# Attention block on eight cores: changes to the start, to the normalisation of the second image, and to the last products

### Which function is being tuned?

```python
def _L0_conv_ref(x, gn_scale, gn_bias, wq, bq, wk, bk, wv, bv, wo, bo):
    # x: (16, 256, 32, 32) f32; 8 groups, 8 heads of 32 channels, N = 1024 positions
    xn = _group_norm(x, gn_scale, gn_bias).reshape(B, Cc, N)
    q = jnp.einsum('oc,bcn->bon', wq, xn) + bq[None, :, None]
    ...                                   # k and v likewise
    attn = jnp.einsum('bhcn,bhcm->bhnm', q, k) * (1.0 / jnp.sqrt(jnp.float32(d)))
    attn = jax.nn.softmax(attn, axis=-1)
    out = jnp.einsum('bhnm,bhcm->bhcn', attn, v).reshape(B, Cc, N)
    out = jnp.einsum('oc,bcn->bon', wo, out) + bo[None, :, None]
    return x + out.reshape(B, Cc, H, W)
```

### What was edited?

The host lays the weights out so that each partition's row is contiguous, and the query and key weights are loaded, rounded and split by halves of their output channels, those of the first group first. Statistics are taken tile by tile. `mean` averages the means of the first half of x (a pivot) and is issued after three of the four statistics; `var` takes the deviations from the pivot and their squares in one product, and VectorE corrects for the pivot. Gain and offset are formed from one operation per tile. The first query and key projections are interleaved by tile. Three warm-up products ahead of `mean` and one ahead of the first projection go. The value job (2, 1) takes the place of `bias` in the prologue, and `bias` moves to step 1. The bound of step 13 is drained in VectorE's step 13 in place of 14; the splits of the second x move to steps 16 and 17, the roundings to 11, 13, 15 and 16, and GpSimd's additions of the third section wait for them. In the last products the terms of the first output tile come together.

```diff
     (6, ("mean",)), (7, ("var",)), (0, ("q", 0, 0, 1)), (1, ("k", 0, 0, 1)), (4, ("k", 1, 0, 1)),
     (2, ("norm", "q", 0, 0, 1)), (5, ("q", 1, 0, 1)), (3, ("norm", "k", 0, 0, 1)), (2, ("norm", "k", 1, 0, 1)),
     (3, ("norm", "q", 1, 0, 1)), (6, ("v", 0, 1)), (7, ("bound", 0, 1)), (7, ("v", 1, 1)),
-    (6, ("bias",)),
+    (6, ("v", 2, 1)),
 ]
 
 PROLOGUE_DRAINS = [
     ("mean",), ("var",), ("q", 0, 0, 1), ("k", 0, 0, 1), ("norm", "q", 0, 0, 1), ("norm", "k", 0, 0, 1),
     ("norm", "k", 1, 0, 1), ("norm", "q", 1, 0, 1), ("bound", 0, 1), ("k", 1, 0, 1), ("q", 1, 0, 1),
-    ("bias",),
 ]
 
 FIRST_JOBS = [
-    (1, 6, ("v", 2, 0)), (2, 7, ("v", 3, 0)), (3, 6, ("q", 0, 1, 0)),
+    (1, 7, ("bias",)), (2, 7, ("v", 3, 0)), (3, 6, ("q", 0, 1, 0)),
     (3, 7, ("mean",)), (4, 7, ("var",)), (5, 6, ("k", 1, 1, 0)), (6, 7, ("norm", "q", 0, 1, 0)),
...
-STATS_STEPS, AGGREGATE_STEP, RSTD_STEP, GAINS_STEP, X_STEPS = (1, 1, 2, 2), 3, 5, 6, (11, 13, 16, 17)
-
-
-BOUND_LINKS = 5
+STATS_STEPS, AGGREGATE_STEP, RSTD_STEP, GAINS_STEP, X_STEPS = (1, 1, 2, 2), 3, 5, 6, (11, 13, 15, 16)
+
+X_SPLIT_STEPS = (16, 16, 17, 17)
+
+
+WEIGHTS = [("q", 0), ("k", 0), "v", ("q", 1), ("k", 1)]
+
+
+EARLY_DRAINS = [("bound", 1, 0)], []
+
+
+BOUND_LINKS, GN_LINKS = 5, 2 * CT + 2
...
-    return 2 + sum(j[0] == "v" for i in range(bd.b) for _, _, j in JOBS[i]) + \
+    return 3 + sum(j[0] == "v" for i in range(bd.b) for _, _, j in JOBS[i]) + \
...
-            for n, w in (("q", wqT), ("k", wkT), ("v", wvT), ("o", woT)):
-                sp.dma_start(raw[n], w.rearrange("(t p) o -> p t o", p=P)).then_inc(w_loaded[n], 16)
+            for piece, w in ((("q", 0), wqT[0]), (("k", 0), wkT[0]), ("v", wvT), (("q", 1), wqT[1]), (("k", 1), wkT[1]),
+                             ("o", woT)):
+                sp.dma_start(raw[piece].rearrange("p t o -> p (t o)"), w).then_inc(w_loaded[piece], 16)
...
+                            if s // MB == X_SPLIT_STEPS[0] // MB and not bd.last:
+                                pool.wait_ge(x_split, len(CHUNKS) * (bd.b + 2))
                             nc.gpsimd.tensor_tensor(acc_g[:, hs, :], probs[:, (T - 1) % RING, hs, :],
                                                     probs[:, T % RING, hs, :], ALU.add).then_inc(added_g, 1)
...
+            for piece in WEIGHTS[3:]:
+                round_weight(piece)
             copy_values(Before, ("v", 0, 1), Before.number(("v", 0, 1)) - 1)
             round_weight("o")
...
-                    if T == 0:
-                        copy_values(Before, ("v", 1, 1), Before.number(("v", 1, 1)) - 1)
+                    if T < 2:
+                        copy_values(Before, ("v", T + 1, 1), Before.number(("v", T + 1, 1)) - 1)
...
             def statistics(b, i):
 
-                h, t = CHUNKS[i]
+                t, h = i // NH, i % NH
...
-                nc.vector.tensor_tensor(gn[:, GAIN, :], gn[:, RSTD, :], vec[:, GN_SCALE, :], ALU.mult)\
-                    .then_inc(gn_link, 1)
-                dve.wait_ge(gn_link, 1 + (CT + 3) * b + CT + 2)
-                nc.vector.tensor_tensor(gn[:, TMP, :], gn[:, MEAN, :], gn[:, GAIN, :], ALU.mult).then_inc(gn_link, 1)
-                dve.wait_ge(gn_link, 1 + (CT + 3) * (b + 1))
-                nc.vector.tensor_tensor(gn[:, OFFSET, :], vec[:, GN_BIAS, :], gn[:, TMP, :], ALU.subtract)\
-                    .then_inc(offset_ready, 1)
+                dve.wait_ge(gn_link, 1 + GN_LINKS * (b + 1))
+                for t in range(CT):
+                    nc.vector.scalar_tensor_tensor(out=gn[:, OFFSET, t:t + 1], in0=gn[:, TMP, t:t + 1],
+                                                   scalar=gn[:, RSTD, t:t + 1], in1=vec[:, GN_BIAS, t:t + 1],
+                                                   op0=ALU.mult, op1=ALU.add).then_inc(offset_ready, 1)
+                    if t == 0:
+                        nc.vector.tensor_tensor(gn[:, GAIN, :], gn[:, RSTD, :], vec[:, GN_SCALE, :], ALU.mult)\
+                            .then_inc(gain_ready, 1)
...
                 elif job[0] == "mean":
+                    dve.wait_ge(gn_link, 1 + GN_LINKS * (bd.b + 1) + CT)
                     nc.vector.tensor_tensor(gn[:, DEV, :], mv[:, :, 0], bank[:, 0:CT], ALU.subtract).then_inc(gn_link, 1)
-                    dve.wait_ge(gn_link, 1 + (CT + 3) * (bd.b + 1) + CT + 1)
+                    dve.wait_ge(gn_link, 1 + GN_LINKS * (bd.b + 1) + CT + 1)
                     for t in range(CT):
                         deviation_t = gn[:, DEV, t:t + 1]
                         nc.vector.scalar_tensor_tensor(out=gn[:, SPREAD, t:t + 1], in0=deviation_t, scalar=deviation_t,
@@ -748,7 +776,23 @@
                                                        op1=ALU.add).then_inc(spread_ready, 1)
                     nc.vector.tensor_copy(gn[:, MEAN, :], bank[:, 0:CT]).then_inc(job_drained, 1)
                 elif job[0] == "var":
-                    nc.vector.tensor_scalar(gn[:, VAR, :], bank[:, 0:CT], EPS, None, ALU.add).then_inc(job_drained, 1)
+                    links = 1 + GN_LINKS * (bd.b + 1) + CT + 1
+                    for t in range(CT):
+                        nc.vector.tensor_scalar(gn[:, TMP, t:t + 1], bank[:, t:t + 1], bank[:, t:t + 1], None, ALU.mult)\
+                            .then_inc(gn_link, 1)
+                    dve.wait_ge(gn_link, links + CT)
+                    nc.vector.scalar_tensor_tensor(out=gn[:, VAR, :], in0=bank[:, CT:2 * CT], scalar=EPS,
+                                                   in1=gn[:, TMP, :], op0=ALU.add, op1=ALU.subtract)\
+                        .then_inc(var_ready, 1)
+                    dve.wait_ge(job_drained, bd.drained(("mean",)))
+                    nc.vector.tensor_tensor(gn[:, DEV, :], gn[:, MEAN, :], bank[:, 0:CT], ALU.add)\
+                        .then_inc(job_drained, 1)
+                    dve.wait_ge(job_drained, bd.drained(job))
+                    dve.wait_ge(var_ready, bd.b + 2)
+                    dve.wait_ge(vec_loaded, 16)
+                    nc.vector.scalar_tensor_tensor(out=gn[:, TMP, :], in0=gn[:, DEV, :], scalar=-1.0,
+                                                   in1=vec[:, GN_SCALE, :], op0=ALU.mult, op1=ALU.mult)\
+                        .then_inc(gn_link, 1)
...
-                if job == ("mean",):
-                    split_weight("q")
-                elif job == ("var",):
-                    split_weight("k")
-                    dve.wait_ge(vec_loaded, 16)
+                if job == ("var",):
+                    for piece in WEIGHTS[:2]:
+                        split_weight(piece)
...
-                        if job[0] != "v" and job not in LAST_RESIDUALS[bd.b]:
+                        if job[0] != "v" and job not in LAST_RESIDUALS[bd.b] and job not in EARLY_DRAINS[bd.b]:
                             drain(bd, job, p)
                         if job[0] == "sums":
                             normalize_output(SECTIONS * bd.b + job[1] - 1)
+                    for p, job in bd.at(s):
+                        if job in EARLY_DRAINS[bd.b]:
+                            drain(bd, job, p)
...
-                        if s - 1 in X_STEPS:
-                            scale_x(bd.b + 1, X_STEPS.index(s - 1))
-                            split_x(bd.b + 1, X_STEPS.index(s - 1))
+                        for i in range(len(CHUNKS)):
+                            if s == X_SPLIT_STEPS[i]:
+                                scale_x(bd.b + 1, i)
+                                split_x(bd.b + 1, i)
...
+            def first_products(p):
+
+                parts_of = [(kind, wh[kind], wl[kind], banks[BANK[p + i]]) for i, kind in enumerate("qk")]
+                for i in range(len(parts_of)):
+                    bank_free(p + i)
+                done = {}
+
+                def product(i, a, c, t):
+                    kind, high, low, bank = parts_of[i]
+                    if a == 0 and c == 0:
+                        pe.wait_ge(weights_rounded, WEIGHTS.index((kind, 0)) + 1)
+                        pe.wait_ge(x_rounded, t + 1)
+                    elif a == 1:
+                        pe.wait_ge(weights_split, WEIGHTS.index((kind, 0)) + 1)
+                    else:
+                        pe.wait_ge(x_split, t + 1)
+                    done[i] = done.get(i, 0) + 1
+                    return nc.tensor.matmul(bank[:, :], (high, low)[a][:, t, 0:P], (xh, xl)[c][:, t, 0:HALF],
+                                            start=done[i] == 1, stop=done[i] == len(SPLIT_TERMS) * CT)
+
+                for i in range(2):
+                    product(i, 0, 0, 0)
+                    product(i, 1, 0, 0)
+                product(0, 0, 0, 1)
+                product(0, 1, 0, 1)
+                product(0, 0, 1, 0)
+                product(1, 0, 0, 1)
+                product(0, 0, 1, 1).then_inc(job_filled, 1)
+                product(1, 1, 0, 1)
+                product(1, 0, 1, 0)
+                product(1, 0, 1, 1).then_inc(job_filled, 1)
...
+                        for i in range(1, 3):
```

(81 more changed lines are left out.)

7 lines of the change are left out of this document (2 added, 5 removed).

### What does the profiler show before the change?

How to read it: one execution, slowest core, us unless ns; L and a number is a source line. 1 busy time by engine, 2 the same in 40 slices (tenths; PEclk the granted TensorE clock), 3 DMA queues, 4 the chain that set the end, 5 groups by cost and what they waited for, 6 DMA issues and landing times.

```text
span 219.5 us, 3350 instructions; the slowest of 8 cores (216.7 to 219.5 us)
## 1 busy us (share of the span) xinstructions
PE 206.3 (94%) x1234; PEld 108.7 (50%) x1234; DVE 170.3 (78%) x217; ACT 165.5 (75%) x182; POOL 58.2 (27%) x30
## 2 busy tenths in 40 slices
PE   2799999999998999989999999999999999999991
PEld 2577866555323535546655455554554334345340
DVE  2586554898799999993999399988997599298662
ACT  2256596999899779986888879995779599676700
POOL 8517744130800080005200260008000800440000
PEclk9999999999999999999999999999999999999999
DMA  7924550333400032323000043330020200000022
GB/s 140 342 97 174 213 191 3 143 145 136 153 1 0 3 143 96 145 83 113 0 4 0 0 148 143 145 143 3 0 99 35 61 3 1 0 0 3 32 63 96
DMA packets 10260, 18.12 MB, mean 83 GB/s; under 512 B 1280, under 2 KB 2304, under 8 KB 10240
## 3 DMA queue, kind: packets, MB, share of 16 engines
q1 hardware_dynamic: 9808, 17.33, 22.6%
q10 hardware_dynamic: 432, 0.53, 0.7%
HBM read 3.18 MB, written 2.10 MB: 24 GB/s over the span
## 4 chain that ended last, share of the span: by engine, by line
PE 48%; DVE 7%; ACT 5%; issue 5%; DVEq 0%; ACTq 0%
PE st L995 17%; PE po L1008 15%; PE pj L836 6%; ACT probs L554 5%; PE pj L901 3%; PE pj L935 3%; DVE acc_v L767 2%; DVE xl L620 1%; PE po L901 1%; PE pj L1067 1%; DVE scaled L611 1%; DVE part_l L721 1%; DVE scratch L685 1%; DVE xs L708 0%; PE pj L995 0%
## 5 line engine op out<-in xcount | busy, mean ns | idle before, releaser
L554 ACT ACTIVATE probs<-st,neg_bound 128x1024 f32<-128x1024 f32 x124 | 131.8, 1117 | 27.1 <-PE st L995 24.2
L767 DVE TENSOR_TENSOR acc_v<-acc_v,probs 128x2048 f32<-128x2048 f32 x34 | 77.8, 2288 | 2.9 <-ACT probs L554 1.1
L995 PE MATMUL st<-qs,ks 128*128 128x512 f32 x244 | 75.6, 422 | 1.6 <-ACT probs L554 1.3
L448 POOL TENSOR_TENSOR acc_g<-probs 128x1024 f32<-128x1024 f32 x16 | 38.3, 2417 | 118.3 <-ACT probs L554 118.3
L1008 PE MATMUL po<-probs,v 128*32 128x512 f32 x512 | 63.4, 600 | 0.0
L995 PEld LDWEIGHTS st<-qs,ks 128*128 128x128 f32 x244 | 40.2, 188 | 41.5 <-ACT probs L554 30.5
L1008 PEld LDWEIGHTS po<-probs,v 128*32 128x32 f32 x512 | 12.5, 108 | 29.0 <-issue 27.5
L767 DVE TENSOR_TENSOR acc_v<-acc_g,probs 128x2048 f32<-128x2048 f32 x8 | 18.3, 2284 | 2.9 <-POOL acc_g L448 2.9
L721 DVE SCALAR_TENSOR_TENSOR part_l<-pj,vec,part_h 128x512 fp32r<-128x512 f32 x12 | 9.0, 746 | 7.3 <-ACT part_h L467 7.3
L685 DVE STREAM_TRANSPOSE scratch<-pj 128x512 f32<-128x512 f32 x7 | 5.0, 713 | 11.5 <-PE pj L901 11.5
L1016 PE MATMUL st<-group_mean 128*128 128x128 f32 x26 | 7.6, 455 | 5.7 <-DMA xs<-x 5.4
(11 more groups left out here) (147 smaller groups left out, 208.5 us busy)
## 6 DMA issues: line engine op xcount, KB each, us to landing
qs<-part_h SPq DMA_DIRECT2D x16, 256.0 KB, 2.5
ks<-part_h SPq DMA_DIRECT2D x12, 256.0 KB, 2.5
qs<-part_l SPq DMA_DIRECT2D x8, 256.0 KB, 2.5
ks<-part_l SPq DMA_DIRECT2D x6, 256.0 KB, 2.5
out<-xs SPq DMA_DIRECT2D x3, 512.0 KB, 4.3
xs<-x SPq DMA_DIRECT2D x1, 1024.0 KB, 7.5
ks<-oh SPq DMA_DIRECT2D x4, 256.0 KB, 2.5
xs<-x SPq DMA_DIRECT2D x2, 256.0 KB, 4.6
```

The source lines that it names most:

```text
L448: nc.gpsimd.tensor_tensor(acc_g[:, hs, :], probs[:, (T - 1) % RING, hs, :], probs[:, T % RING, hs, :], ALU.add).then_inc(added_g, 1)
L554: nc.scalar.activation(probs[:, T % RING, 2 * h:2 * h + 2, :], score_pairs[pair_of_scores(2 * T + h)], ACT.Exp, bias=neg_bound[:, g:g + 1] ...
L767: nc.vector.tensor_tensor(acc_v[:, :, :], before[:, :, :], probs[:, T % RING, :, :], ALU.add).then_inc(added_v, 1)
L995: ins = nc.tensor.matmul(score_pairs[pair_of_scores(k)][:, j, :], ks[:, g, 2 * e + j, P * m:P * m + P], qs[:, g, 2 * e + j, HALF * h:HALF ...
```

### How long did it take before?

| what | value |
|---|---|
| time, median of 3 runs | 221.13 us |
| the profiled execution: its own time, and the span of its slowest core | 221.29 us, 219.5 us |
| TensorE matmul busy | 206.3 us (94%) |
| VectorE busy | 170.3 us (78%) |
| ScalarE busy | 165.5 us (75%) |
| GpSimd busy | 58.2 us (27%) |
| chain that ended last, share of TensorE | 48% |
| last group of stores issued | 215.41 us |

### What was predicted before the run?

TensorE was taken to hardly pause between about 27 us and the last products, so earlier starts and removed waits count. Start 1.1, value job 0.2, middle 0.6 and end 0.2 sum to 2.1 us: 219.0 us, range 217.6 to 220.5.

### Faster or slower?

Change in run time: -0.51%.

The changed kernel takes 220.09 us (median of 4 runs, 219.98 to 220.24), the kernel before 221.12 us in the same comparison: a ratio of 0.9949, 95% interval 0.9932 to 0.9967. That is 1.03 us less; 219.0 us had been forecast.

A forecast was written before the change was run, and what follows sets the result against it.

The forecast's parts named there:

- the start: Normalisation of the first x, up to its rounding at 13.28 us: claimed a net gain of 1.1 us.
- the end: Last residuals: the first can start about 0.2 us earlier than 214.64 us, the second follows; claimed 0.2 us.
- The statistic that leaves the path: First x: VectorE begins three statistics at 7.17 us; one, 0.63 us, was to leave the path.
- the earlier mean product: First normalisation: the mean product no longer waits for the last statistic and the aggregation, worth about 0.6 us.
- the correction: Correction for the pivot, ahead of the power in the first normalisation: a cost, giving back about 0.35 us.
- The shorter gain and offset: Ahead of the rounding of x at 13.28 us: claimed to save about 0.2 us.
- the sum: All gains over the kernel: 1.1 + 0.2 + 0.6 + 0.2 = 2.1 us, giving 219.0 us.
- The value job in place of the bias: Job order on TensorE: claimed to fill a pause of TensorE, 0.2 us.
- The middle: Scores at 71.55 us and splits of the second x: early bound and splits apart from GpSimd, net 0.6 us.
- the first splits may hold the projection that reads them: Caution in the middle: the first two splits may hold TensorE for about as long as was won.
- fewer warm-up products would keep TensorE at its slow pace: First projections: some fifteen more products at the slow pace, about 3 us, giving 222.0 us; chance 5%.

### Why was the prediction right in direction and too large in size?

The main cause of the outcome: the change made the normalisation of the first image 1.54 us shorter (rounding of x at 11.97 us in place of 13.51, medians of the cores), and 1.1 us of it was lost again before the second pair of exponentials (step 1), because TensorE stood 0.96 to 1.37 us waiting for the stacked keys (the projection's results, which six transfers in a row copy to where the scores read them), which it had never waited for before. Two things made the keys late. The changed number and timing of instructions brought an instruction fetch into the stacking transfers, whose last one then landed 3.4 to 3.7 us after its issue in place of 2.6; with nothing changed but 24 waits that always hold on VectorE and on ScalarE, the fetch came before the transfers, they took 2.6 to 2.7 us again, the way from the rounding of x to the second pair was as long as before the change (15.88 us, and 15.97), and the kernel took 0.9913 of the time of the kernel before, in place of 0.9949. And the interleaving finished the first query part about 0.8 us later after the rounding of x, and its stacking is issued ahead of the keys' on one queue; with the old order of these twelve products alone put back the same way took 16.34 us in place of 17.06, and the kernel 219.31 us in place of 220.09 us (0.9925, 95% interval 0.9895 to 0.9955, which overlaps 0.9932 to 0.9967: this part is shown by the events and not by the time). The two are not additive shares: TensorE waits for the later of its own work and the keys, and either remedy takes 0.9 to 1.0 us of the same median wait of 1.26 us. What is kept beyond the start is 0.45 us from the turn to the third section and 0.2 us at the end.

Point by point:

- The start was to gain 1.1 us at the rounding of x: it gained 1.54 us. The statistic that leaves the path, the earlier mean product and the correction were to bring 0.9 us together ahead of the power and brought 0.97 us. The shorter gain and offset, sized at 0.2 us, brought 0.34 us (0.36 us from the end of the power to the rounding of x, in place of 0.70, medians). The other 0.3 us was in no term of the sum: the power itself took 0.71 us on seven of the eight cores, where it had taken 1.01 us on six; why was not tested.
- The step that failed is that this net gain was carried whole to the end of the sum. What lies between the rounding of x and the first scores was taken as unchanged, though the diff reorders the first projections, and the transfers that stack their results were not in the sum. There 1.2 us was lost (the first scores came 0.35 us earlier than before, the rounding 1.54 us), and 0.1 us of it came back by the second pair.
- The fetch was in no term either. The Trainium skill, "Runtime: NRT & Kernel Launch", section "Instruction fetch mechanics", has it that an engine's sequencer fetches its instructions through a DMA queue of its own while it executes, at a cost that is mostly hidden. The trace agrees on the queue; the cost was not hidden here: the transfers beside it landed up to 1.1 us late.
- The value job in place of the bias was to fill a pause of TensorE, for 0.2 us. It does the reverse as long as TensorE starts its scores late: the second pair of exponentials comes 4.50 us after the first scores, and with the old job order alone put back 3.96 us (medians; the cores agree within 0.03 us), and it came 0.59 us earlier. The time did not show it (219.82 us, 0.9959 of the kernel before, interval 0.9929 to 0.9989). With the old order of the first projections back as well, the time was 0.9926 of the kernel before and not told apart from 0.9925 without the old job order; on seven cores the way from the rounding of x to the second pair was 16.11 us on average, against 16.41 us without the old job order, and on the eighth TensorE ran at a granted clock of 0.50 after standing 1.53 us. Whether the old job order pays there stays open.
- The middle was to gain 0.6 us, with the caution that the first splits may hold the projection that reads them. It gained 0.45 us at step 24 in the two profiled executions. Undoing its parts gave 0.27 us for the bound that is drained early and 0.13 us for the moved splits: GpSimd's additions no longer stretch a split to 2.8 us, but the projection of step 17 now waits (0.68 us in its longest stop), as feared. The Trainium skill, "GPSIMD Engine Reference", section "Specifications", says that GpSimd shares its SBUF interfaces with VectorE and contends with instructions in a mode that uses two ports or with two SBUF inputs; the trace agrees for the split, which has two such inputs: 2.86 us beside the additions and 0.69 us apart. The scaling, which reads one tensor, was stretched too, 1.94 us against 0.54.
- The end was to gain 0.2 us: between the exponentials of step 24 and the last residual it gained 0.2 us. This part was not undone by itself.
- That fewer warm-up products would keep TensorE at its slow pace did not happen. The 0.43 us interval between products of 512 columns gave way to 0.23 us at 16.5 us (median of the cores), against 18.1 us before: 1.6 us earlier, and the products themselves began 1.5 us earlier. The granted clock of the stretch reads 1.00 in both kernels' views, so the pace is told here by the intervals.
- The size of the gain at the start is not the same in every execution: three kernels with the changed start (the changed one, one with the splits of the second x at their old steps, one with the bound drained late as well) had the second pair at 29.03, 29.33 and 29.57 us, against 29.48 us before.

### What carries over to other kernels?

A gain at the head of a chain has to be followed through every queue to the instruction that uses it; here the projections' results pass through six transfers issued in order, and what finishes first decides when the last is issued. Interleaving two products to keep an engine busy delays the first result, and that is a loss wherever the first result heads a serial queue. When transfers take longer than in a neighbouring version although the bytes per us are the same, look for an instruction packet among them, and move it with instructions that do nothing before blaming the data. Compare events over all cores, not on the slowest one, and take the distance between two events of the same core: that from step 15 to step 24 was 27.48 to 27.52 us on every core of the five kernels that share this stretch, while the landing of x shifted every later event by up to 0.7 us from one execution to another (medians of the cores from 7.23 to 7.98 us).

### What did the runs show of the hardware?

An instruction fetch of one packet (0.01 MB, 0.31 us by its record on most cores) went with stacking transfers of 256 KB whose landing was up to 1.1 us late in the changed kernel, from the moment it came and for as long as the transfers ran back to back: those that had landed before it took 2.5 to 2.6 us. With both orders of before put back the packet itself took 1.39 and 1.41 us on two cores, and there the last key transfer landed 4.54 and 4.46 us after its issue, against 3.6 to 3.7 us on the others. The total rate did not fall; it looks as if one of the 16 DMA engines falls behind and each transfer is done only when that one is, but which one, and why it loses more than the packet itself takes, was not shown. Nor was it tried which of the two engines with added waits owns the fetch. The wait that it caused could cost more than its own length: on the two cores where TensorE had stood 1.53 us, one with both orders put back and one with the middle undone, the granted clock then fell to 0.50 (1.2 GHz), for nearly 7 and some 3 us, and the second pair of exponentials came 5.2 to 5.3 us after the first, where in the changed kernel it comes 3.5 to 3.7 us after. That the place of a few instructions can be worth 0.8 us in a kernel of 220 us was the surprise of this study.
